# Decoder layer: cross-attention, output projection and network as one program, with a segmented maximum per bank

### What is the reference?

```python
x  = layernorm(x + diff_self_attention(x))        # 16 differential heads
q  = ln_heads(x @ Wq + bq)                        # 16 heads of 32
k  = ln_heads(cat(y @ Wk + bk, y_dca @ Wk_dca))   # y: the 496 main keys, y_dca: the last 16
p  = softmax(q @ k_main.T * scale); pd = softmax(q @ k_dca.T * scale)
x  = layernorm(x + (p @ v_main + pd @ v_dca) @ Wo + bo)
g  = x @ ((wq_gate - 128) * s_gate).T             # 512 -> 1408, integer weights
u  = x @ ((wq_up - 128) * s_up).T
x  = layernorm(x + (silu(g) * u) @ ((wq_down - 128) * s_down).T)
```

### Which lines change?

The three programs after `front` become one, `back`. A table (CROSS_STEPS) gives the tokens of each quarter step in TensorE's order: S is one or two uses of a score bank, T0 and T1 are pairs of shifted matmuls, p a product with values, D, d, sum the sums and the product of the last keys, N1 and N2 ScalarE's logarithm and exponential. A bank of scores is read by one reduction into 32 maxima of 16 keys each; at the end of a head one copy takes the last 16 keys' maxima and one reduction the largest of the other 31. There are three banks instead of two, and scores run 16 tokens (31 uses) ahead. Both softmaxes' sums lie in one buffer. GpSimd adds the two outputs (`combine`).

The network's weights are fetched during the heads in pieces, converted to fp32, their largest value is found, and they go back to memory as scratch or stay in place. Whether a weight needs a low part is tested by a flag that TensorE reads (`value_load`); for these weights it takes the second branch. Wo is loaded and split in heads 13 and 14, the results of the first three batches beside the last heads, and the halves of the projection's tiles (six matmuls each) stand in the places of the scores from step 61 on. The program's first transfers are ordered anew: key rows and two gathers first.

```diff
-        LEAD = 6 * TT + (2 if cross else 4)
-        SHARE = (5, 4, 4, 4) if cross else (8, 3, 3, 3)
...
-                            dve.tensor_reduce(neg_max[:, h % 2, col:col + 1], bank[:, 0:NK], AX_X, ALU.max,
-                                              negate=True)
-                            red = dve.tensor_reduce(neg_max[:, h % 2, 16 + col:17 + col], bank[:, NK:S], AX_X,
-                                                    ALU.max, negate=True)
...
-                        dve.tensor_tensor(out[:, g % 2, :], diff[:, 0, :], first[:, :], ALU.add
-                                          ).then_inc(sems["out_done"], 1)
...
-    attention(nc, t, scratch, "cross")
-    cross_output(nc, t, scratch)
-    ffn(nc, t, scratch)
+CROSS_STEPS = (("T0", "S", "T1", "S", "sum", "p", "S"),
+               ("S", "T0", "T1", "S", "p", "N1"),
+               ("T0", "D", "S", "N2", "d", "T1", "S", "p", "S"),
+               ("T0", "T1", "S", "p"))
...
+    SLOTS, PB, NS = 4, 4, 3
+    LEAD = 16
...
+    plan = [("S", key) for token in stream[:LEAD] for key in token]
+    taken, placed = LEAD, 0
+    for st in range(STEPS + 2 * TT):
+        h, c = divmod(st, TT)
+        plan.append(("step", st))
+        for token in CROSS_STEPS[c]:
+            if token == "S":
+                if taken < len(stream):
+                    plan += [("S", key) for key in stream[taken]]
+                    taken += 1
+                elif st > STEPS - TT and placed < len(halves):
+                    plan.append(("wo", *halves[placed]))
+                    placed += 1
+            elif token in ("T0", "T1"):
+                if h < NH:
+                    plan.append(("T", st, int(token[1])))
+            elif token == "p":
+                if 2 <= st < STEPS + 2:
+                    plan.append(("p", *divmod(st - 2, TT)))
+            elif 1 <= h <= NH:
+                plan.append((token, h - 1))
+    TURN_AT = 14
+    for i, half in halves[placed:]:
+        if (i, half) == (TURN_AT, 0):
+            plan.append(("turn",))
+        plan.append(("wo", i, half))
...
+    SPLIT_AT = {3: (0, 1), 4: (2, 3)}
...
+                def load_down(part):
+                    if part == 0:
+                        sp.wait_ge(x2_done, 2 * TT)
+                        product(sp, "d", NH - NHB - 1)
+                    else:
+                        product(sp, "d", NH - 1)
+                    a, b = ((0, 5), (5, FC))[part]
+                    for n in range(2):
+                        sp.wait_ge(peek_out[n], DMA * ((FC + 1 - n) // 2))
+                    sp.dma_start(down_raw[:, a:b, :], scratch["down"][a:b].rearrange("c p e -> p c e")
+                                 ).then_inc(down_in[part], DMA)
...
+                def load_lo():
+                    sp.wait_ge(wo_full, len(TILES))
+                    sp.wait_ge(biased, len(TILES))
...
+                sp.dma_start(key_rows[STACK:ROWS, :], t["key_rows"]).then_inc(rows_in, DMA)
+                gather(0)
+                gather(1)
+                sp.dma_start(ident[:, :], t["ident"]).then_inc(const_in, DMA)
+                sp.dma_start(masks[:, :], t["masks"]).then_inc(const_in, DMA)
+                load_v(0)
+                gather(2)
+                bias(0)
+                gather(3)
+                load_v(1)
+                sp.dma_start(bo[:, :], t["xbo"].partition_broadcast(P)).then_inc(bo_in, DMA)
+                sp.dma_start(bo[:, :], t["xbo"].partition_broadcast(P)).then_inc(bo_in, DMA)
+                bias(1)
+                for h in range(NH):
+                    if h + SLOTS < NH:
+                        gather(h + SLOTS)
+                    if h == NH - SLOTS:
+                        load_wo()
+                    if h == NH - SLOTS + 1:
+                        load_o(0)
+                    if h + 2 < NH:
+                        bias(h + 2)
+                    if 0 <= h - 1 < len(UP):
+                        load_up(h - 1)
+                    if 0 <= h - 1 < FC:
+                        load_peek(h - 1)
+                    if 0 <= h - 2 < FC:
+                        store_peek(h - 2)
+                    if 0 <= h - 3 < len(UP):
+                        store_up(h - 3)
+                    if h in (NHB + 1, 2 * NHB + 1):
+                        load_v(h // NHB + 1)
+                    if h:
+                        store(h - 1)
+                    if h == NH - SLOTS:
+                        load_z(1)
+                    if h == NH - SLOTS + 1:
+                        load_z(0)
+                    if h == NH - SLOTS + 2:
+                        load_o(1)
+                load_o(2)
...
+                lo_parts = pe.value_load(largest[0:1, 2:3].bitcast(I32))
+                with pe.If(lo_parts != 0):
+                    pe.wait_ge(lo_done, len(UP) + FC)
+                    network(THREE, THREE)
+                with pe.Else():
+                    network(STATIONARY_WHOLE, MOVING_WHOLE)
...
+                        dve.tensor_reduce(minima[:, h % 2, col, :], tile[:, :].rearrange("p (g k) -> p g k", k=DCA), AX_X,
+                                          ALU.max, negate=True).then_inc(scores_read, 1)
+                        if col == 15:
+                            dve.wait_ge(scores_read, i + 1)
+                            if h >= 2:
+                                dve.wait_ge(scores_ready, use_at["maxima", h - 2] + 1)
+                            dve.tensor_copy(neg_max[:, h % 2, 16:32], minima[:, h % 2, :, SEGMENTS - 1])
+                            dve.tensor_reduce(neg_max[:, h % 2, 0:16], minima[:, h % 2, :, 0:SEGMENTS - 1], AX_X, ALU.min
+                                              ).then_inc(maxima_done, 1)
+                        return
...
+                def combine(h):
+                    pool.wait_ge(output_read, 2 * h + 2)
+                    if h >= 2:
+                        pool.wait_ge(out_stored[h % 2], DMA * (h // 2))
+                    pool.tensor_tensor(out[:, h % 2, :], first[:, :], second[:, :], ALU.add).then_inc(out_done, 1)
...
+                        if c == 3 and 0 <= h - 5 < len(UP):
+                            peak_up(h - 5)
+                        if c == 1 and 0 <= h - 3 < FC:
+                            peak_down(h - 3)
+                        if key[1] == TT * (NH - 2) - 1:
+                            dve.wait_ge(peak_done, len(UP))
+                            dve.wait_ge(peeked, FC)
+                            dve.tensor_reduce(largest[:, 0:1], peaks[:, :], AX_X, ALU.max).then_inc(largest_done, 1)
+                        for k in SPLIT_AT.get(key[1] - TT * (NH - 3), ()):
+                            lower_wo(k)
+                        for batch in range(B - 1):
+                            for k in SPLIT_AT.get(key[1] - TT * (NH - 2 + batch), ()):
+                                lower_o(batch, k)
...
+    back(nc, t, scratch)
```

1364 lines of the change are left out of this document (705 added, 659 removed).

### What does the profiler show before the change?

How to read it: one execution, slowest core, us unless ns; L and a number is a source line. 1 busy time by engine, 2 the same in 40 slices (tenths; PEclk the granted TensorE clock), 3 DMA queues, 4 the chain that set the end, 5 groups by cost and what they waited for, 6 DMA issues and landing times. The chain is left out here.

```text
span 1636.3 us, 20740 instructions
## 1 busy us (share of the span) xinstructions
PE 1398.1 (85%) x7023; PEld 801.8 (49%) x7023; DVE 1039.6 (64%) x1840; ACT 785.7 (48%) x1052; POOL 629.3 (38%) x310
## 2 busy tenths in 40 slices
PE   8989988888888888989973699999995847999996
PEld 6767333333333332667752233333331635888885
DVE  7756677777877775467552577777773864343443
ACT  4221566666666667467743054454445324232332
POOL 4223577777776567022111054444444600011011
PEclk9999799999999999999987598999998876999998
DMA  7563122222221221455332933333301654001101
GB/s 273 193 206 117 40 67 74 79 82 77 79 72 54 66 79 40 149 193 213 122 148 71 267 80 92 92 93 92 92 15 62 229 202 148 1 15 38 52 1 52
DMA packets 91313, 168.32 MB, mean 103 GB/s; under 512 B 15685, under 2 KB 18501, under 8 KB 90697
## 3 DMA queue, kind: packets, MB, share of 16 engines
q1 hardware_dynamic: 91208, 166.98, 32.0%
HBM read 104.00 MB, written 61.87 MB: 101 GB/s over the span
## 5 line engine op out<-in xcount | busy, mean ns | idle before, releaser
L1163 DVE TENSOR_REDUCE self_neg_max<-self_ps_s 128x1 f32<-128x512 f32 x512 | 322.9, 683 | 114.0 <-PE self_ps_s L703 114.0
L923 ACT ACTIVATE self_probs<-self_ps_t 128x1024 f32<-128x1024 f32 x256 | 248.6, 1022 | 108.3 <-PE self_ps_t L726 105.5
L1695 DVE TENSOR_REDUCE cross_neg_max<-cross_ps_s 128x1 f32<-128x496 f32 x256 | 171.2, 669 | 87.3 <-PE cross_ps_s L1549 85.3
L1066 POOL TENSOR_TENSOR self_partial<-self_probs 128x1024 f32<-128x1024 f32 x64 | 156.8, 2469 | 158.4 <-ACT self_probs L923 158.4
L703 PE MATMUL self_ps_s<-self_k_stack,self_q_stack 48*128 48x512 f32 x512 | 175.8, 444 | 38.7 <-DVE self_neg_max L1163 31.6
L1656 ACT ACTIVATE cross_probs<-cross_ps_t 128x1024 f32<-128x1024 f32 x128 | 125.4, 1022 | 147.6 <-PE cross_ps_t L1571 147.4
L1549 PE MATMUL cross_ps_s<-cross_k_stack,cross_q_stack 96*128 96x512 f32 x256 | 129.1, 514 | 55.9 <-DMA cross_k_stack<-scratch_ck 30.0
L751 PE MATMUL self_ps_o<-self_probs,self_v 128*32 128x512 f32 x1024 | 139.7, 618 | 24.3 <-DVE self_first L1193 12.6
L1066 POOL TENSOR_TENSOR self_partial<-self_partial,self_probs 128x1024 f32<-128x1024 f32 x64 | 157.3, 2481 | 2.7 <-ACT self_probs L923 1.5
L1679 POOL TENSOR_TENSOR cross_partial<-cross_probs 128x1024 f32<-128x1024 f32 x32 | 75.7, 2388 | 214.6 <-ACT cross_probs L1656 214.6
L1549 PEld LDWEIGHTS cross_ps_s<-cross_k_stack,cross_q_stack 96*128 96x128 f32 x256 | 54.0, 212 | 174.9 <-DVE cross_neg_max L1697 135.2
(11 more groups left out here) (278 smaller groups left out, 2702.3 us busy)
## 6 DMA issues: line engine op xcount, KB each, us to landing
self_q_stack<-scratch_q SPq DMA_DIRECT2D x192, 64.0 KB, 2.2
self_k_stack<-scratch_k SPq DMA_DIRECT2D x192, 64.0 KB, 2.2
cross_q_stack<-scratch_cq SPq DMA_DIRECT2D x48, 256.0 KB, 4.0
cross_k_stack<-scratch_ck SPq DMA_DIRECT2D x48, 256.0 KB, 6.0
scratch_q<-parts SPq DMA_DIRECT2D x8, 1024.0 KB, 4.0
scratch_k<-parts SPq DMA_DIRECT2D x8, 1024.0 KB, 4.0
scratch_ck<-m_parts SPq DMA_DIRECT2D x16, 512.0 KB, 2.7
scratch_cq<-m_parts SPq DMA_DIRECT2D x16, 512.0 KB, 2.7
```

What stands on the lines that cost most here:

```text
L923: act.activation(probs[:, st % PB, 2 * pair:2 * pair + 2, :], slot[:, :, :], ACT.Exp, scale=SCALE).then_inc(turn_read, 1)
L1066: pool.tensor_tensor(total, former if c == 1 else total, probs[:, st % PB, heads, :], ALU.add).then_inc(added, 1)
L1163: dve.tensor_reduce(neg_max[:, h % 2, col:col + 1], bank[:, :], AX_X, ALU.max, negate=True).then_inc(scores_read, 1)
L1695: dve.tensor_reduce(neg_max[:, h % 2, col:col + 1], bank[:, 0:NK], AX_X, ALU.max, negate=True)
```

### What were the times without the change?

| what | before |
|---|---|
| median of 3 runs | 1636.02 us (1633.31 to 1637.28) |
| profiled execution, its own time | 1637.92 us |
| its span | 1636.3 us |
| TensorE busy in the span | 1398.1 us (85%) |
| VectorE, ScalarE, GpSimd busy | 1039.6, 785.7 and 629.3 us |
| moved by DMA | 168.32 MB, 103 GB/s in the mean |

### What happened to the run time?

Faster: a run takes 8.0% less time than it did.

The changed kernel takes 1503.92 us in the median of four runs (1501.70 to 1507.48) against 1634.69 before: a ratio of 0.920 (95% interval 0.918 to 0.922), 131 us less. The forecast was 1510, the range 1488 to 1545. The profiled execution took 1504.33 us, its span is 1502.5.

The account below looks back on a forecast made before the run. TensorE was taken as the limit in the heads (floor 16.3 us, 17.2 with waits); the terms start the network 127.1 us earlier, plus 1 us added, taking the profiled 1637.9 to 1511.9, median 1510, range 1488 to 1545.

Parts of the forecast that it names:

- Start: Start of cross-attention: first scores at 897.2, first shifted matmul at 917 (bounds 913 and 932), 31 bank reads taking 19.2 us.
- Heads: Thirteen cross-attention heads: TensorE floor 16.3 us plus 0.9 of waits, 17.2 each instead of 19.9, ending at 1152.6.
- Head 0: First cross-attention head, without products: 8.4 us at full clock, twice that at half; 12 taken, ending at 929.
- VectorE, put at 13.1 us a head: VectorE's work per cross-attention head: 14.8 us before, 13.1 after (14.8 if minima slow), either below TensorE's 16.3.
- The reasons for the heads' gain: Heads: the 2.51 us addition moves to GpSimd, one bank read saves a second costing 0.163, with three banks.
- Head 14: Second-last head: 12.7 us of TensorE work, 7 of stall, 2.3 for the fallen clock: 22 (bounds 12.7 and 27).
- Head 15: Last head: 12.4 us plus six projection halves of 1.36 between its matmuls, 20.6, ending at 1195.2.
- Projection and branch: Between head 15 and the network: 48 us of projection to 1243.2, then 5.5 for flag and branch.
- the rival in which VectorE paces the tail: Projection: splits slow beside GpSimd make VectorE set the pace, 16 us more, 1526; chance 0.2.
- The branch step: Ahead of the network: TensorE reads the flag and jumps, 5.5 us, from a row of 6.19 idle put down to issue.
- Network: Program's end: same 260 us of matmuls, plus 1 us for loading low parts and GpSimd splitting them.
- The reduction of minima: VectorE in each head: 0.69 us taken, bound 2.4 beside GpSimd; by the skill a reduction does not contend.

Follow-up runs that it names:

- e_no_peaks: Changed kernel without the reductions that find the network weights' peaks, flag worked out from a constant: 1496.8 us.
- e_up_late: Changed kernel with gate and up weights loaded, converted and stored behind the projection instead of beside the heads, without their peak reductions: 1563.4 us.
- e_split_late: Changed kernel with VectorE's four splits of Wo behind the last maxima instead of between the last banks: 1497.0 us.
- v_best: Changed kernel with Wo splits behind the last maxima, peaks where VectorE awaits transposed maxima (gate/up in halves), last batch's splits before the normalisations: 1502.2 us.
- e_add_apart: Changed kernel with the addition of the outputs on VectorE instead of GpSimd, at the start of a head: 1518.8 us.
- e_no_lo: Changed kernel without the flag's read and branch, the loads of the low parts and GpSimd's splits of them: 1506.3 us.
- e_two_banks: Changed kernel with two score banks instead of three, in the projection as well: 1540.3 us.
- e_two_and_two: Changed kernel with two score banks and two reductions per bank: 1545.2 us.
- e_old_heads: Changed kernel with two banks, two reductions per bank and the addition of the outputs on VectorE in a head's last quarter: 1588.6 us.
- e_add_dve: Changed kernel with the addition of the outputs on VectorE instead of GpSimd, in a head's last quarter ahead of the peak: 1551.6 us.

### Why the prediction came out, step by step

- **Start.** 28.8 us from the first load to the first shifted matmul were predicted, and 28.2 measured. The mechanism held as well: reading the banks set the pace, with 18 scores in 10.74 us, 0.60 each. The absolute times, 891.9 and 911.2, are 5 to 6 earlier than written, 5.2 of it from `front`.
- **Heads.** A floor of 16.3 was predicted, and 16.1 measured in heads 1 and 2. From the first shifted matmul of head 0 to that of head 14 (1145.15) it was 233.9 us against 235.6, but two misses hide in this. Head 0 took 15.2 and not 12, since the granted clock was at half, 0.50, until 921.8; the thirteen heads behind it took 16.8 each and not 17.2, 4.9 less together. What the waits are the prediction left open. They are VectorE's peaks and ScalarE's conversions (e_no_peaks, e_up_late). VectorE, put at 13.1 us a head, was busy for 14.6 (182.79 of 213 us), which is still below TensorE's pace. The 19.9 us of a head before was a mean that takes in the last heads, which have few scores left; between sums a head there takes 20.7.
- **The reasons for the heads' gain.** The prediction put the moved addition first and the single reduction beside it. Undone by itself in the changed kernel, the addition costs 15 to 48 us by its place, the third bank 25 in the middle, the reduction 3.
- **Head 14.** 22 us predicted, 21.9 measured (to 1167.06), but by another way. The prediction had TensorE waiting for the bias of head 15. The row ahead that I took for head 15's first shifted matmuls is the second quarter of head 14, and no wait for that bias is in the profile; TensorE, whose matmuls come in the order of the plan, waited for a bank and for the maxima to transpose, ahead of the sums of head 13. The cause, four splits on VectorE, was named rightly (e_split_late); that the number fits as well is luck.
- **Head 15.** 20.6 predicted, 23.9 measured: its first sums waited 1.22 us for ScalarE and 1.66 for GpSimd. This term was missing. The waits don't come from those of head 14: they are 1.22 and 1.66 in v_best too, where most of the latter are gone. In e_add_apart, where GpSimd doesn't add the outputs, the second is gone. Why ScalarE is late was not tested.
- **Projection and branch.** 48 and 5.5 predicted. The projection took 52.6 to the network's first matmul, or 52.1 without the idle time of 0.47 ahead of it; 4.7 of it are the waits ahead of tile 8, a partial case of the rival in which VectorE paces the tail. The branch step failed: TensorE was idle for 0.47 us ahead of the network's first matmul (first row below), and without a branch the middle is 1.1 shorter (e_no_lo). The 6.19 us of the earlier trace rows were then mostly the wait for x2, whose loads were issued only 5.56 us ahead of the transposes (second row, from the kernel before). The Trainium skill, "Runtime: NRT & Kernel Launch", Instruction fetch mechanics, has a taken branch stall for a fetch when its target isn't in the fetched window. No row here names such a stall, but what TensorE idles around the branch isn't the same everywhere: at most 0.47 us in this kernel and six others, 1.5 to 2.0 in e_two_banks, e_two_and_two, e_old_heads and v_best, and 7.1 in e_up_late beside the loads of the low parts.

```profile
1243.58 0.47 PE L113 MATMUL cross_ps_t<-f_y_hi,f_up_hi 128*128 128x512 f32 x1 [0.47 <-issue]
```

```profile
1366.14 4.35 SPq L1989 DMA_DIRECT2D f_x<-scratch_x  x8
```

- **Network.** 261.5 predicted, 258.9 measured. The low parts cost nothing in this kernel (e_no_lo), and 12 to 14 us where the normalisation falls beside their splits (v_best).

The errors of single terms (3.3 and 4.1 too little for head 15 and the projection; 5.0 too much for the branch, 2.6 for the network, 1.7 for the heads, 0.7 for the start and head 14) cancelled to 2.6 us, which is luck. `front` accounts for another 5.2 us between the profiles; the medians, 1510 and 1503.9, lie 6.1 apart.

On GpSimd's neighbours the Trainium skill, "SBUF — State Buffer", Who interferes with whom, held: by it a reduction doesn't contend with GpSimd on this chip, and an instruction with two SBUF inputs does when GpSimd reads SBUF. The long peak, a reduction of 1408 columns from SBUF, took 1.61 us with GpSimd adding beside it all the time, and 1.60 in those heads of e_add_dve where GpSimd was idle. The first split of Wo, which has two SBUF inputs, took 3.89 us, most of them beside a GpSimd addition, and the one behind it, without, 0.68. The reduction of minima, of which the prediction spoke, took 0.66 us but began as GpSimd's addition ended, and so shows nothing of this. The same section lets a scalar operation (`tensor_scalar`) from SBUF contend too, in a mode that uses both ports: the normalisation's 13.18 against 1.92 us agrees.

### What carries over to other kernels?

Where an engine must free a buffer for TensorE, look at the longest time it spends between two such releases, against the buffers in hand, before its total. Here sixteen more short reductions a head, one behind each bank, cost 3 us in all, and one instruction of up to 4 us a head cost 48. Put the engine's other work where it waits for TensorE anyway. When a wait in one stage is removed, look at which instruction on GpSimd now meets which on VectorE in the next: of 16 us won, 14 were lost there. And a forecast that fits in its total should still be read term by term: here a branch priced ten times too high and two terms too small nearly cancelled.

### What was not expected of the hardware?

The prediction had no term for a VectorE instruction with one SBUF input and an output in SBUF being held up by GpSimd. Beside GpSimd's subtractions of 3.4 us it took 3.3 us instead of 0.48 (four in 13.18 against 1.92). And `front`, the same code, ended 5.2 us apart in two executions, as much as a small edit is worth. Intervals inside a profile leave this out, but they scatter too: head 0 differed by 2.0 us in e_split_late, ahead of its edit.
